# A pre-layernorm attention and ternary FFN layer: the probabilities' PSUM copy merged, and the second layernorm's sums moved into the next tile

**Profiler page.** How to read it: one execution, slowest core, us unless ns; L and a number is a source line. 1 busy time by engine, 2 the same in 40 slices (tenths; PEclk the granted TensorE clock), 3 DMA queues, 4 the chain that set the end, 5 groups by cost and what they waited for, 6 DMA issues and landing times.

```text
span 3295.3 us, 43615 instructions; the slowest of 8 cores (3274.7 to 3295.3 us)
## 1 busy us (share of the span) xinstructions
PE 2287.1 (69%) x13196; PEld 1074.1 (33%) x13196; DVE 2086.7 (63%) x3711; ACT 1160.7 (35%) x2192; POOL 17.8 (1%) x36
## 2 busy tenths in 40 slices
PE   0376676676666666666656388888888888888886
PEld 0133333333333333333333133333333333333332
DVE  1245545545455656656566577777887877777775
ACT  1345545545544444444444222222222222222221
POOL 0000000000000000000000000000000000000000
PEclk9877777777777677776867699999999999999998
DMA  4222122122111111122222310000000000000000
GB/s 144 95 74 65 58 71 65 58 71 65 57 54 55 55 56 51 58 65 77 74 68 74 125 51 26 26 13 26 26 26 26 26 26 26 26 26 26 15 24 20
DMA packets 94365, 170.88 MB, mean 52 GB/s; under 512 B 41138, under 2 KB 41394, under 8 KB 93619
## 3 DMA queue, kind: packets, MB, share of 16 engines
q1 hardware_dynamic: 84480, 125.86, 12.5%
q10 hardware_dynamic: 5044, 25.44, 2.4%
q0 software_dynamic: 4608, 16.78, 1.3%
HBM read 126.09 MB, written 41.95 MB: 51 GB/s over the span
## 4 chain that ended last, share of the span: by engine, by line
PE 53%; DVE 22%; ACT 12%; issue 7%; DMA 5%; DVEq 1%; ACTq 1%; SPq 0%; POOLq 0%
PE psC L1189 15%; PE psA L984 7%; PE psB L984 7%; PE psA L550 5%; ACT hqT L1173 4%; PE psB L550 4%; PE psC L788 4%; DVE probs L706 3%; DVE cells L650 3%; DVE cells L655 2%; PE psC L550 2%; DVE wqch L426 2%; ACT qT L603 2%; DMA xin<-xc 2%; DMA wstgB<-wqkv 2%
## 5 line engine op out<-in xcount | busy, mean ns | idle before, releaser
L1189 PE MATMUL psC<-W2qT,hqT 128*128 128x512 bf16 x2048 | 486.3, 389 | 127.0 <-ACT hqT L1173 127.0
L1189 PEld LDWEIGHTS psC<-W2qT,hqT 128*128 128x128 bf16 x2048 | 191.8, 99 | 372.1 <-issue 175.4
L984 PE MATMUL psA<-W1qT,xqT 128*128 128x512 bf16 x1024 | 255.1, 394 | 0.0
L1008 DVE TENSOR_REDUCE cells<-h_sb 128x1 f32<-128x1024 f32 x128 | 156.2, 1220 | 147.7 <-ACT h_sb L1001 137.7
L984 PE MATMUL psB<-W1qT,xqT 128*128 128x512 bf16 x1024 | 243.2, 380 | 0.0
L765 PE MATMUL psC<-probsT,v_hist 128*64 128x128 bf16 x1024 | 102.0, 288 | 178.0 <-ACT probsT L741 132.1
L956 DVE TENSOR_TENSOR tib<-t1a,tfb 128x1024 f32<-128x1024 f32 x160 | 196.0, 1225 | 16.6
L706 DVE TENSOR_SCALAR probs<-probs,cells 128x256 bf16<-128x256 bf16 x512 | 146.6, 286 | 56.2 <-DVE probs L706 1.0
L568 DVE CAST k_sb<-psB 128x1024 bf16<-128x1024 f32 x32 | 39.2, 1225 | 222.3 <-PE psB L550 222.3
L1173 ACT ACTIVATE hqT<-psD 128x1024 bf16<-128x1024 bf16 x64 | 65.5, 1024 | 320.2 <-PE psD L1163 320.2
L1173 ACT ACTIVATE hqT<-psF 128x1024 bf16<-128x1024 bf16 x64 | 65.6, 1024 | 319.1 <-PE psF L1163 319.1
(11 more groups left out here) (161 smaller groups left out, 3756.5 us busy)
## 6 DMA issues: line engine op xcount, KB each, us to landing
wstage<-w SPq DMA_DIRECT2D x256, 256.0 KB, 2.6
xin<-xc SPq DMA_DIRECT2D x32, 512.0 KB, 4.6
x1sp<-x1b SPq DMA_DIRECT2D x32, 512.0 KB, 2.9
y<-outbuf POOLq DMA_DIRECT2D x32, 512.0 KB, 5.0
x1b<-x1sp SPq DMA_DIRECT2D x22, 512.0 KB, 4.1
w2td<-w2st SPq DMA_DIRECT2D x64, 128.0 KB, 2.0
W2qT<-w2td ACTq DMA_DIRECT2D x4, 2048.0 KB, 14.1
wstgA<-wqkv ACTq DMA_DIRECT2D x8, 768.0 KB, 5.5
```

Source lines behind the costliest of these rows:

```text
L984: e.matmul(out=p[:, nn * 512:(nn + 1) * 512], lhsT=xqT[:, cc * 128:(cc + 1) * 128], rhs=W1qT[:, cc * HF + jj * 1024 + nn * 512: cc * HF + ...
L1008: op("dve", lambda e, jj=j, c=cl: e.tensor_reduce(out=c[:, FH + jj:FH + jj + 1], in_=h_sb[:, jj * 1024:(jj + 1) * 1024], axis=AX.X, op=ALU ...
L1189: pv = op("pe", lambda e, nn=n, kk=k: e.matmul(out=psC[:, nn * 512:(nn + 1) * 512], lhsT=hqT[:, kk * 128:(kk + 1) * 128], rhs=W2qT[:, kk * ...
```

**Timings so far.**

- time, median of three runs: 3296.53 us
- the profiled execution: 3296.9 us, span 3295.3 us (slowest core; all cores 3274.7 to 3295.3)
- TensorE matmul busy: 2287.1 us (69%)
- VectorE busy: 2086.7 us (63%)
- ScalarE busy: 1160.7 us (35%)
- ScalarE copies of 128x1024 bf16 from psD, L1173: 1024 ns each
- chain that ended last: PE 53%, DVE 22%, ACT 12%, issue 7%, DMA 5%

**Reference program.**

```python
# x: (16, 2048, 1024) f32
def attn(x, w_qkv, w_out):                     # 16 heads of 64, window 128
    qkv = (x @ w_qkv).reshape(b, s, 3, H, DH)
    q, k, v = (qkv[:, :, 0], qkv[:, :, 1], qkv[:, :, 2])
    scores = jnp.einsum('bihd,bjhd->bhij', q, k) * scale
    allowed = (j <= i) & (j > i - 128)
    attn = jax.nn.softmax(jnp.where(allowed, scores, -jnp.inf), axis=-1)
    return jnp.einsum('bhij,bjhd->bihd', attn, v).reshape(b, s, d) @ w_out

def bitlinear(x, W, b):
    w_scale = jnp.clip(jnp.mean(jnp.abs(W)), EPS, None)
    Wq = jnp.clip(jnp.round(W / w_scale), -1.0, 1.0) * w_scale
    x_scale = jnp.clip(jnp.max(jnp.abs(x), axis=-1, keepdims=True), EPS, None)
    xq = jnp.clip(jnp.round(x * (127 / x_scale)), -128, 127) * (x_scale / 127)
    return jnp.einsum('bnd,hd->bnh', xq, Wq) + b

x = x + attn(layernorm(x), w_qkv, w_out)
x = x + bitlinear(gelu(bitlinear(layernorm(x), W1, b1)), W2, b2)   # 1024 -> 4096 -> 1024
```

**Patch.** Two things. In `a_pt`, all eight transposes of a head group go into one PSUM buffer and one ScalarE copy of 128x1024 takes them out, where there were two buffers and two copies of 128x512; the products in `a_av` then all wait for that copy. And `a_ln2_acc(t)` is recorded no longer at the end of tile t but in tile t + 1, between the exponentials of head group 0 and `a_ln2_fin`; only the last tile keeps it where it was.

```diff
         def a_pt(t, g):
-            sp0, k0 = next_stage()
-            sp1, k1 = next_stage()
-            war = (ms.get(("av", t, g - 1), 0) if g >= 1
-                   else ms.get(("av", t - 1, 3), 0))
-            pv3 = pv7 = None
+            sp, key = next_stage()
+            pv = None
             for j in range(8):
                 if j == 0:
-                    w = [(sV, ms[("pn0", t, g)]), psum_free[k0]]
+                    w = [(sV, ms[("pn0", t, g)]), psum_free[key]]
                 elif j == 4:
-                    w = [(sV, ms[("pn", t, g)]), psum_free[k1]]
+                    w = [(sV, ms[("pn", t, g)])]
                 else:
                     w = []
-                p = sp0 if j < 4 else sp1
-                pv = op("pe", lambda e, jj=j, g_=g, pp=p: e.transpose(
-                    out=pp[:, (jj % 4) * 128:(jj % 4 + 1) * 128],
+                pv = op("pe", lambda e, jj=j, g_=g, p=sp: e.transpose(
+                    out=p[:, jj * 128:(jj + 1) * 128],
                     in_=probsn[g_ % 2][:, jj * 128:(jj + 1) * 128],
                     identity=identb),
-                    waits=w, inc=(sP if j in (3, 7) else None))
...
+                    waits=w, inc=(sP if j == 7 else None))
+            ms[("pT_mm", t, g)] = pv
+            wv = [(sP, pv)]
...
-            v0 = op("act", lambda e, g_=g, p=sp0: e.activation(
-                out=probsT[g_ % 2][:, 0:512], in_=p[:, 0:512],
-                func=AF.Copy), waits=[(sP, pv3), (sP, war)], inc=sA)
-            v = op("act", lambda e, g_=g, p=sp1: e.activation(
-                out=probsT[g_ % 2][:, 512:1024], in_=p[:, 0:512],
-                func=AF.Copy), waits=[(sP, pv7)], inc=sA)
...
+            v = op("act", lambda e, g_=g, p=sp: e.activation(
+                out=probsT[g_ % 2], in_=p, func=AF.Copy), waits=wv, inc=sA)
+            psum_free[key] = (sA, v)
             ms[("pT", t, g)] = v
 
         def a_av(t, g):
...
-                    wv = [(sA, ms[("pT0" if hh < 2 else "pT", t, g)]),
-                          (sV, ms[("v_sb", t)])]
+                    wv = [(sA, ms[("pT", t, g)]), (sV, ms[("v_sb", t)])]
...
             a_sm_max(t, 0)
             a_sm_exp(t, 0)
             if t > 0:
+                a_ln2_acc(t - 1)
                 a_ln2_fin(t - 1)
             a_scores(t, 1)
             a_sm_max(t, 1)
...
             if t + 1 < nt:
                 a_qkv(t + 1, 2)
-            a_ln2_acc(t)
+            if t + 1 >= nt:
+                a_ln2_acc(t)
```

More of the change, by code:

```diff
@@ L717, in a_pt @@
         def a_pt(t, g):
-            sp0, k0 = next_stage()
-            sp1, k1 = next_stage()
-            war = (ms.get(("av", t, g - 1), 0) if g >= 1
-                   else ms.get(("av", t - 1, 3), 0))
-            pv3 = pv7 = None
+            sp, key = next_stage()
+            pv = None
             for j in range(8):
                 if j == 0:
-                    w = [(sV, ms[("pn0", t, g)]), psum_free[k0]]
+                    w = [(sV, ms[("pn0", t, g)]), psum_free[key]]
                 elif j == 4:
-                    w = [(sV, ms[("pn", t, g)]), psum_free[k1]]
+                    w = [(sV, ms[("pn", t, g)])]
                 else:
                     w = []
-                p = sp0 if j < 4 else sp1
-                pv = op("pe", lambda e, jj=j, g_=g, pp=p: e.transpose(
-                    out=pp[:, (jj % 4) * 128:(jj % 4 + 1) * 128],
+                pv = op("pe", lambda e, jj=j, g_=g, p=sp: e.transpose(
+                    out=p[:, jj * 128:(jj + 1) * 128],
                     in_=probsn[g_ % 2][:, jj * 128:(jj + 1) * 128],
                     identity=identb),
-                    waits=w, inc=(sP if j in (3, 7) else None))
[L736 to L740, removed]
-            v0 = op("act", lambda e, g_=g, p=sp0: e.activation(
-                out=probsT[g_ % 2][:, 0:512], in_=p[:, 0:512],
-                func=AF.Copy), waits=[(sP, pv3), (sP, war)], inc=sA)
-            v = op("act", lambda e, g_=g, p=sp1: e.activation(
-                out=probsT[g_ % 2][:, 512:1024], in_=p[:, 0:512],
-                func=AF.Copy), waits=[(sP, pv7)], inc=sA)
-            psum_free[k0] = (sA, v0)
-            psum_free[k1] = (sA, v)
-            ms[("pT0", t, g)] = v0
+                    waits=w, inc=(sP if j == 7 else None))
+            ms[("pT_mm", t, g)] = pv
+            wv = [(sP, pv)]
+            if g >= 1:
+                wv.append((sP, ms.get(("av", t, g - 1), 0)))
+            else:
+                wv.append((sP, ms.get(("av", t - 1, 3), 0)))
+            v = op("act", lambda e, g_=g, p=sp: e.activation(
+                out=probsT[g_ % 2], in_=p, func=AF.Copy), waits=wv, inc=sA)
+            psum_free[key] = (sA, v)
             ms[("pT", t, g)] = v
```

**Estimate beforehand.** The prediction took each attention tile as one chain through VectorE, ScalarE and TensorE, with no slack behind the delayed maxima. It summed 3296.5 + 118 (moved sums) - 20 (merged copy) = 3395 us, range 3365 to 3420.

**Effect.** Slower: a run takes 4.7% more time than it did.

The changed kernel takes 3456.08 us (median of nine runs) against 3297.03 us before: ratio 1.0474, 95% interval 1.0449 to 1.0498. The chip has a second, slower state that some executions fall into, and every ratio and interval here is taken from the others alone, so it differs a little from the quotient of the medians. Slower, as forecast, but by more than the range allowed. Measured a second time, on one chip beside the kernel before, it gave 1.0449 (1.0407 to 1.0492).

What follows compares the result with a forecast made beforehand.

Steps and rivals of the forecast that it cites:

- the size of the stall: Attention half: the moved sums delay VectorE's statistics and group 1's maxima, 3.5 to 4.0 us in each of 31 tiles, say 118 us.
- the credit for the copy: Attention half: the merged copy of the transposed probabilities saves a net 0.6 us per tile, 20 us in 32 tiles.
- Taking the passes out of the tile's end gains nothing: End of an attention tile: ScalarE still waits 3.38 us for the next input after the two passes, so removing them gains nothing.
- VectorE's statistics start 4.0 us later: Ahead of group 1's maxima: statistics start at about 1363.6 instead of 1359.54 us, since ScalarE ends the passes at 1363.5.
- the forecast's upper bound: Moved sums in the attention half: 4.0 us in each of 31 tiles, plus 124 us.
- the lower bound: Moved sums in the attention half: ScalarE's exponentials of group 1 move by 3.5 us in each of 31 tiles, plus 109 us.
- One merged copy frees ScalarE 0.2 to 0.3 us earlier in each group: Transposed probabilities: one 1.02 us copy replaces halves spanning 1.29 us, but the first half of the products waits 0.4 us longer.
- If the stall only fills waits that come anyway: Later in the tile, ScalarE's and TensorE's existing waits absorb the delay; the copy's 20 us remain, about 3276 us; faster: 4%.

**Why the kernel became slower, and where the forecast fell short.**

The main cause is one wait. The change records the second layernorm's sums (two ScalarE passes) between the exponentials of head group 0 and three tiny VectorE instructions that read them, and those stand on VectorE ahead of the row maxima of head group 1. VectorE has to sit idle until ScalarE has gone through four exponentials and both passes: its idle time in front of the first of these instructions (153 ns long) rose from 5.3 to 143.3 us. With the sums alone moved the kernel took 3438.7 us, ratio 1.0422, and the attention half was 143.8 us longer, of which 138 us are this wait; most of the rest is TensorE's q product, slower at a lower clock. With the passes left at the new place and only their readers put behind the normalisation of group 0, it took 3335.0 us, ratio 1.0092, and 108.9 of the 143.8 us were back. So it is the reader's place on VectorE that costs, not ScalarE's 2.4 us in a busy stretch.

The forecast was 3395 us, 98 us more than before; measured were about 156 us more (4.74% of 3297.03). Two terms of its sum failed, the size of the stall (118 us, measured 143.8) and the credit for the copy (20 us, measured 5.0). Point by point:

- "Taking the passes out of the tile's end gains nothing, since ScalarE waits for the next input there anyway." Right. With passes of 8 columns in place of 1024 there, the ratio was 0.9997 (0.9956 to 1.0038).
- "VectorE's statistics start 4.0 us later, and the exponentials of group 1, which wait for the maxima, 3.5 us; nothing behind takes this up: 109 to 124 us in 31 tiles, say 118." The mechanism was right and its size too small: 143.8 us, 4.64 us a tile. Three things made it small. The tile that the 4.0 us were read from had an idle time of 0.46 us ahead of the statistics. That is not the rule: over all 32 tiles the idle time there sums to 5.3 us, 1.7 of them in the last tile, which leaves 0.12 us for each of the others. The 31 stalls of the changed kernel are 4.57 us each ((143.3 - 1.7) / 31), which is 4.45 us more. (In the compared tile it was 4.36 us, since the passes there began after 0.37 us of idle time, where 0.09 us is usual.) In 31 tiles this makes 138 us in place of the 124 us of the forecast's upper bound. Then the smaller shift of ScalarE, 3.5 us, was let in as the lower bound, although VectorE, next free for the normalisation of group 0, is the one that the chain goes through: in the tile compared, the group's maxima came 4.36 us later, and so did its normalisation (1361.92 us before; 1457.02 - 90.74 = 1366.28 after). And TensorE's clock was left out: with the sums alone moved, the q product's matmuls took 8.1 us more in the half, and the wait behind them grew by 8.2 us, which is most of what the half lost beyond the stalls.
- "One merged copy frees ScalarE 0.2 to 0.3 us earlier in each group; net of the later products 0.6 us a tile, 20 us." Wrong as a gain in time. The merged copy alone gave 0.9985 (0.9954 to 1.0016), and 5.0 us in the attention half. The size read from group 0 of one tile doesn't hold in every group: measured from the start of a group's normalisation to the end of its copy, means over 31 tiles and eight cores, the copy alone merged ends 0.07 us earlier in group 0, 0.26 in group 1 and 0.27 in group 3, but 0.04 us later in group 2, where the first half used to be copied while the second was still being transposed. The lines of group 2, the kernel before first:

```profile
1382.22 0.60 ACT L741 ACTIVATE probsT<-psF 128x512 bf16<-128x512 bf16 x1 [0.42 <-PE psF L731]
...
1383.43 0.60 ACT L744 ACTIVATE probsT<-psD 128x512 bf16<-128x512 bf16 x1 [0.61 <-PE psD L731]
```

```profile
1478.44 1.02 ACT L738 ACTIVATE probsT<-psF 128x1024 bf16<-128x1024 bf16 x1 [1.49 <-PE psF L727]
```

  And where ScalarE does get free earlier, it waits again: behind the copy and exponentials of group 1, the wait of its next copy (L535, of the transposed layernorm) for TensorE grows from 2.00 us in the kernel before to 2.27 us in the changed one. The step that failed is that time saved on ScalarE was booked in the sum, though the same timeline showed ScalarE waiting for TensorE a few instructions later. The lines, the kernel before first:

```profile
1380.78 1.01 ACT L535 COPY xlnT<-psD 128x1024 bf16<-128x1024 bf16 x1 [2.00 <-PE psD L529]
```

```profile
1475.94 1.01 ACT L535 COPY xlnT<-psD 128x1024 bf16<-128x1024 bf16 x1 [2.27 <-PE psD L529]
```

  The Trainium skill, page "Perfetto Trace Analysis", section "Optimizing Scalar/DVE Operations", says that "grouping and performing larger operations can improve throughput if the engine is saturated". It promises nothing for an engine that is not saturated, and this case agrees: ScalarE is busy 35% of the span, and the ratio is 0.9985 with an interval across 1.
- "If the stall only fills waits that come anyway, 3276 us." It didn't: 138.1 us of wait became 143.8 us of time.
- Left out of the forecast: what follows the attention half, mainly the FFN half, was 9.6 us longer (1430.7 against 1421.1 us, means of eight cores), 24 us longer on the slowest core of the profile. The change leaves its code alone. On core 1 the granted clock from 2800 to 3200 us was 0.98 before and 0.89 after, part of the time at the lower of its two levels. In a second measurement the excess was 6.5 us. With the sums alone moved it was 3.1 us, with the copy alone merged 2.5 us, and 3.1 us even with short passes at their old place, so some 3 us of it seem to be the one profile of the kernel before. For the rest no run tells whether the change brings it about.

The terms in the changed kernel, then: 143.8 us for the moved sums, -5.0 us for the merged copy, 9.6 us behind the attention half, which is 148.4 us; the mean core's span grew by 158.1 us (3285.6 to 3443.7). The other 10 us are in the attention half, 149.4 us more where the parts alone give 138.8; in the second measurement of the same kernel the excess is 7.2 us. VectorE's wait for TensorE's q and k products holds it: with both parts that wait grew by 15.5 us (12.8 in the second measurement), where the parts alone give 5.2 us, and the k product's matmuls ran at a granted clock of 0.91 instead of 0.97. Why the clock is lower there stays open.

The direction, the mechanism and the stretch were right; the size of the stall and the copy's credit were not, and the clock was left out.

**What to carry to other kernels.**

The place of a piece of work in one engine's queue is judged by its reader: if an instruction on another engine reads the result and stands, in program order, ahead of critical work, that engine stops for the whole of the writer's queue, not only for the writer. Put the reader behind the critical work (that gave back 108.9 of 143.8 us here), or leave the pair where a gap hides it. When a stall is sized from one tile, look up in the group's total whether the idle time seen there is the usual one, and book time saved on an engine only if that engine isn't waiting again a few instructions later.

**What the runs showed of the hardware.**

A ScalarE pass with an accumulated sum keeps a third of its cost when it is nearly empty. With 8 columns its ACTIVATE takes 0.21 us and the accumulator's read 0.19 us, and the next pass starts 0.39 us after it; with 1024 columns it is 1.06 and 0.19 us, and 1.24 us. Shortening both passes by a factor of 128 therefore takes 1.7 us from a chain of 2.4 us.

TensorE's clock follows the stalls a little. The mean granted clock of the attention half was 0.739 before, 0.717 with the sums alone moved and 0.710 in the changed kernel, and the q and k products took 269.0, 276.8 and 288.6 us there. In the tile compared, TensorE stood idle for 4.06 us ahead of group 0's transposes after the change. It ran at the lower of its two levels, 1.2 GHz, from 1449.8 to 1487.3 us, where the kernel before has 1359.1 to 1389.9 us: 90.7 us later at its start, as the whole tile, but 97.4 us later at its end. So the q product, 16 matmuls of 512 columns further on in that tile, took 6.19 us instead of 5.06, with a granted clock of 0.58 in its stretch against 0.71. The clock fell ahead of the new wait in this tile, and no run varies TensorE's idle time alone, so that the stalls keep it down is argued from these rows, not shown.

```profile
1482.12 6.19 PE L550 MATMUL psA<-wqkv_sb,xlnT 128*128 128x512 bf16 x16
```

```profile
1386.96 5.06 PE L550 MATMUL psA<-wqkv_sb,xlnT 128*128 128x512 bf16 x16
```
